# Moving a head's square and its last three elementwise steps to GpSimd in a graph attention kernel

### What does this kernel compute?

```python
h = jnp.maximum(_layernorm(x, axis=-1), 0.0)                        # x: 8 x 2048 x 256
h = jnp.einsum('bnd,hde->bhne', h, W)                               # 4 heads of 64
e_src = jnp.einsum('bhne,hte->bhtn', h, a_src)
e_dst = jnp.einsum('bhne,hte->bhtn', h, a_dst)
for t in range(n_types):
    mask = (node_adj == t + 1)[:, None]                             # adj: 8 x 2048 x 2048, 0 or 1
    weight = weight + mask * (e_src[..., t, :, None] + e_dst[..., t, None, :])
weight = jax.nn.leaky_relu(weight, negative_slope=0.01)
weight = jnp.where(node_adj[:, None] == 0, NEG, weight)
attention = jax.nn.softmax(weight, axis=-1)
dst = jnp.einsum('bhij,bhje->bhie', attention, h) + bias[None, :, None, :]
out = jax.nn.relu(dst) + h
mu, var = out.mean(axis=-1, keepdims=True), out.var(axis=-1, keepdims=True)
out = (out - mu) / jnp.sqrt(var + EPS) * ln_gamma[None, :, None, :] + ln_beta[None, :, None, :]
return x + out.transpose(0, 2, 1, 3).reshape(b, n, hh * e)
```

### What was edited?

Four operations of every head move to GpSimd, each over 128x1024 f32: the square (from ScalarE) and the product with gamma, the addition to y and the addition of beta (from VectorE). GpSimd then does them in the order: the last three of head n-1, the cast for a later unit, the square of head n. VectorE takes the reciprocal and the scale of head n-2 inside turn 0, ahead of its second mask. On ScalarE the first comparison for the next head waits for `others_done` in place of `masks_done`, the copies out of PSUM stand at other places among the 16 comparisons (one ahead of them, then behind numbers 4, 9 and 14), and the square root is that of head n-1 at the end of the window, not of head n-2 near its start.

```diff
--- before.py
+++ after.py
@@ -821,10 +821,29 @@
                     last = nc.gpsimd.memset(lone[i][:], 0.0)
                 last.then_inc(sums_clear, 1)
 
-                for n in range(units - CASTS_AHEAD):
+                def add_to_y(n):
+
+                    h = n % HEADS
+                    pool.wait_ge(scale_done, done(n))
+                    nc.gpsimd.tensor_tensor(scaled[:], scaled[:], row_of_head(gamma_b, h), ALU.mult
+                                            ).then_inc(gamma_done, 1)
+                    if h == 0:
+                        pool.wait_ge(x_loaded, 16 * done(n // HEADS))
+                    cols = y[:, :, h * HEAD_DIM:(h + 1) * HEAD_DIM]
+                    pool.wait_ge(gamma_done, done(n))
+                    nc.gpsimd.tensor_tensor(cols, cols, scaled[:], ALU.add).then_inc(y_added, 1)
+                    pool.wait_ge(y_added, done(n))
+                    nc.gpsimd.tensor_tensor(cols, cols, row_of_head(beta_b, h), ALU.add
+                                            ).then_inc(y_done, 1)
+
+                for n in range(heads):
                     if n > 0:
-                        pool.wait_ge(centred, done(n - 1))
-                    cast_unit(nc, pool, adj_rows, edge_dram, edge_cast, n + CASTS_AHEAD, n % 2)
+                        add_to_y(n - 1)
+                    if n + CASTS_AHEAD < units:
+                        cast_unit(nc, pool, adj_rows, edge_dram, edge_cast, n + CASTS_AHEAD, n % 2)
+                    pool.wait_ge(centred, done(n))
+                    nc.gpsimd.tensor_tensor(scaled[:], o[:], o[:], ALU.mult).then_inc(squared, 1)
+                add_to_y(heads - 1)
 
             @block.sync
             def _(sp):
@@ -912,8 +931,7 @@
                     if j == 0:
                         act.wait_ge(s_loaded[q], 16 * done(n // 2))
                         act.wait_ge(neg_ready, done(n))
-                    if j % half_tiles == 0:
-                        act.wait_ge(masks_done, done(halves * slots * (n - 1) - halves + j // half_tiles))
+                        act.wait_ge(others_done, done(halves * slots * (n - 1) - 1))
                     one = nc.scalar.activation(of_node(bits[q][:].bitcast(I8), j), s_row[q][:], ACT.Sign,
                                                scale=-1.0, bias=neg_now[q][:, j:j + 1])
                     if j % 4 == 3:
@@ -926,10 +944,6 @@
                     nc.scalar.activation(v_part[u % 2][:], m_ps[u % 2][:, :, COLS:2 * COLS], ACT.Copy
                                          ).then_inc(v_copied, 1)
 
-                def square(n):
-                    act.wait_ge(centred, done(n))
-                    nc.scalar.activation(scaled[:], o[:], ACT.Square).then_inc(squared, 1)
-
                 def head_deviation(n):
                     act.wait_ge(var_done, done(n))
                     nc.scalar.activation(stat[:, 2, :], stat[:, 1, :], ACT.Sqrt, bias=eps[:, 1:2],
@@ -940,21 +954,22 @@
                     n, q = HEADS * b + h, (h + 1) % 2
                     first = isinstance(b, int) and b == 0 and h == 0
                     more = not (last and h == HEADS - 1)
-                    first_two = isinstance(b, int) and b == 0 and h <= 1
                     p = slots * n
+                    if not first:
+                        copy_v(p - 2, slots - 2)
                     if more:
                         take_neg(b + (h + 1) // HEADS, (h + 1) % HEADS, n + 1)
                     for j in range(tiles):
                         if more:
                             compare(n + 1, q, j)
-                        if j == 1 and not first_two:
-                            head_deviation(n - 2)
-                        if j == 3 and not first:
+                        if j == 4 and not first:
                             copy_v(p - 1, slots - 1)
-                        if j in (7, 11, 15):
-                            copy_v(p + j // 4 - 1, j // 4 - 1)
-                        if j == 13 and not first:
-                            square(n - 1)
+                        if j == 9:
+                            copy_v(p, 0)
+                        if j == 14:
+                            copy_v(p + 1, 1)
+                    if not first:
+                        head_deviation(n - 1)
 
                 take_neg(0, 0, 0)
                 for j in range(half_tiles):
@@ -969,9 +984,8 @@
                         head_window(b, h, False)
                 for h in range(HEADS):
                     head_window(batches - 1, h, True)
-                head_deviation(heads - 2)
-                copy_v(passes - 1, slots - 1)
-                square(heads - 1)
+                for u in (slots - 2, slots - 1):
+                    copy_v(passes - slots + u, u)
                 head_deviation(heads - 1)
 
             @block.tensor
@@ -1110,24 +1124,6 @@
                                                    in1=over(stat[:, 3, :]), op0=ALU.mult,
                                                    op1=ALU.mult).then_inc(scale_done, 1)
 
-                def times_gamma(n, b, h):
-                    dve.wait_ge(scale_done, done(n))
-                    nc.vector.tensor_tensor(scaled[:], scaled[:], row_of_head(gamma_b, h), ALU.mult
-                                            ).then_inc(gamma_done, 1)
-
-                def add_to_y(n, b, h):
-                    cols = y[:, :, h * HEAD_DIM:(h + 1) * HEAD_DIM]
-                    if h == 0:
-                        dve.wait_ge(x_loaded, 16 * done(b))
-                    dve.wait_ge(gamma_done, done(n))
-                    nc.vector.tensor_tensor(cols, cols, scaled[:], ALU.add).then_inc(y_added, 1)
-
-                def add_beta(n, h):
-                    cols = y[:, :, h * HEAD_DIM:(h + 1) * HEAD_DIM]
-                    dve.wait_ge(y_added, done(n))
-                    nc.vector.tensor_tensor(cols, cols, row_of_head(beta_b, h), ALU.add
-                                            ).then_inc(y_done, 1)
-
                 def turn(b, h, u):
 
 
@@ -1144,25 +1140,19 @@
                         take_rho(b)
                     if h == 0:
                         dve.wait_ge(at_loaded[u], 16 * done(b))
-                    b2, h2 = b - (h <= 1), (h - 2) % HEADS
                     mask_half(p, n, q, u, 0)
-                    if u == 1 and two_before:
-                        times_gamma(n - 2, b2, h2)
+                    if u == 0 and two_before:
+                        invert_deviation(n - 2)
                     if u >= 2 or before:
                         evacuate(p - 2, bg, ug, hg)
                     mask_half(p, n, q, u, 1)
-                    if u == 2 and two_before:
-                        add_beta(n - 2, h2)
+                    if u == 0 and two_before:
+                        scale(n - 2)
                     other_half(p, u, 0)
                     if u >= 2 or before:
                         fold(p - 2, n if u >= 2 else n - 1, ug)
                     other_half(p, u, 1)
                     check_quarter(p, u, h)
-                    if u == 0 and two_before:
-                        invert_deviation(n - 2)
-                        scale(n - 2)
-                    if u == 1 and two_before:
-                        add_to_y(n - 2, b2, h2)
                     if u == 1 and before:
                         invert_sums(n - 1)
                         weigh(n - 1)
@@ -1185,17 +1175,14 @@
                         for u in range(slots):
                             turn(b, h, u)
                 n = heads - 1
+                invert_deviation(n - 1)
                 evacuate(passes - 2, batches - 1, slots - 2, HEADS - 1)
-                invert_deviation(n - 1)
                 scale(n - 1)
                 fold(passes - 2, n, slots - 2)
-                times_gamma(n - 1, batches - 1, HEADS - 2)
                 evacuate(passes - 1, batches - 1, slots - 1, HEADS - 1)
                 fold(passes - 1, n, slots - 1)
                 invert_sums(n)
-                add_to_y(n - 1, batches - 1, HEADS - 2)
                 weigh(n)
-                add_beta(n - 1, HEADS - 2)
                 add_bias(n, HEADS - 1)
                 relu_add_h(n, batches - 1, HEADS - 1)
                 head_sum(n)
@@ -1203,9 +1190,6 @@
                 variance(n)
                 invert_deviation(n)
                 scale(n)
-                times_gamma(n, batches - 1, HEADS - 1)
-                add_to_y(n, batches - 1, HEADS - 1)
-                add_beta(n, HEADS - 1)
 
 
 def verdict_block(nc, sb, ps, sem, extremes, any_edge, verdict):
```

### Where does the old version spend its time?

The page is one execution under the profiler, slowest core; times in us unless marked ns, Lnnn a source line. Parts: engine busy times, 40 slices in busy tenths (PEclk is TensorE's granted clock), DMA queues, the critical chain, the costliest instruction groups (busy, mean ns, idle before and its releaser), DMA issues. The chain is left out here.

```text
span 1700.1 us, 44098 instructions
## 1 busy us (share of the span) xinstructions
PE 1366.5 (80%) x17836; PEld 1198.6 (71%) x17836; DVE 1528.4 (90%) x2730; ACT 1297.9 (76%) x1265; POOL 173.7 (10%) x180
## 2 busy tenths in 40 slices
PE   3887787724999888799879988898889799889890
PEld 2444444414988888698878877888888698888880
DVE  3888698856899899989989998999899989999994
ACT  2666676738998788888869887888788788878800
POOL 0344354540000000000000000000000000000000
PEclk9889999966999899899989998999899899989995
DMA  6688879798249665956765596759565924444201
GB/s 139 174 241 248 249 212 269 210 297 249 64 89 158 140 161 132 187 128 175 125 126 152 149 156 137 153 131 164 138 181 124 171 102 150 101 102 152 75 2 50
DMA packets 215630, 262.02 MB, mean 154 GB/s; under 512 B 147144, under 2 KB 147536, under 8 KB 204880
## 3 DMA queue, kind: packets, MB, share of 16 engines
q1 hardware_dynamic: 212880, 225.62, 43.8%
q0 software_dynamic: 2560, 33.56, 19.1%
HBM read 253.12 MB, written 106.70 MB: 212 GB/s over the span
## 5 line engine op out<-in xcount | busy, mean ns | idle before, releaser
L992 PE MATMUL m_ps<-uv,mask 128*128 128x130 f16 x8192 | 1026.0, 226 | 82.7 <-DVE other L1034 82.4
L994 PE MATMUL m_ps<-uv,other 128*128 128x130 f16 x8192 | 1025.4, 227 | 1.2 <-issue 1.2
L917 ACT ACTIVATE bits<-s_row,neg_now 128x2048 int8<-128x2048 f32 x504 | 973.3, 1995 | 7.9 <-DMA s_row<-score_cols 4.4
L992 PEld LDWEIGHTS m_ps<-uv,mask 128*128 128x128 fp8e4 x8192 | 829.9, 102 | 115.6 <-issue 115.6
L994 PEld LDWEIGHTS m_ps<-uv,other 128*128 128x128 fp8e4 x8192 | 825.2, 101 | 0.4 <-issue 0.4
L1028 DVE TENSOR_TENSOR mask<-bits,at 128x1024 int32<-128x1024 int32 x256 | 310.8, 1215 | 17.1 <-PE m_ps L994 11.4
L1034 DVE TENSOR_TENSOR other<-mask,at 128x1024 int32<-128x1024 int32 x256 | 311.0, 1215 | 0.0
L986 PE MATMUL m_ps<-lone,eps_row 1*128 1x260 f16 x512 | 81.6, 279 | 122.7 <-DMA lone<-h_sum 50.8
L1051 DVE SCALAR_TENSOR_TENSOR parts<-m_ps,rho_now,v_part 128x130 f32<-128x130 f32 x512 | 144.2, 343 | 32.8 <-ACT v_part L926 32.7
L340 POOL TENSOR_TENSOR tables<-whole,tables 128x520 f16<-128x520 f32 x128 | 154.1, 1207 | 185.9 <-ACT tables L465 185.2
L508 PE MATMUL h_ps<-wx,normed_t 128*128 128x296 f32 x512 | 155.5, 452 | 21.1 <-DVE score L600 21.1
(11 more groups left out here) (77 smaller groups left out, 989.7 us busy)
## 6 DMA issues: line engine op xcount, KB each, us to landing
uv_rows<-tables SPq DMA_DIRECT2D x32, 1040.0 KB, 8.4
uv<-uv_rows SPq DMA_DIRECT2D x32, 1040.0 KB
edge_pairs<-adj_dram POOLq DMA_DIRECT2D x32, 1024.0 KB, 13.9
s_row<-score_cols SPq DMA_DIRECT2D x32, 1024.0 KB, 7.4
h_rows<-haug SPq DMA_DIRECT2D x8, 2080.0 KB
h_own<-h_rows SPq DMA_DIRECT2D x8, 2080.0 KB, 18.4
xt<-x_dram SPq DMA_DIRECT2D x8, 2048.0 KB, 19.4
y<-x_dram SPq DMA_DIRECT2D x8, 2048.0 KB, 19.2
```

The lines of the kernel that those rows point to most:

```text
L917: one = nc.scalar.activation(of_node(bits[q][:].bitcast(I8), j), s_row[q][:], ACT.Sign, scale=-1.0, bias=neg_now[q][:, j:j + 1])
L992: nc.tensor.matmul(sums[:, it, 0:COLS], tile_of(mask[u % 2], j, it), uv[q][:, j, 0:COLS], start=False, stop=False)
L994: last = nc.tensor.matmul(sums[:, it, COLS:2 * COLS], tile_of(other[u % 2], j, it), uv[q][:, j, COLS:2 * COLS], start=False, stop=j == til ...
```

### How fast was the old version?

| | |
|---|---|
| time, median of 3 (lowest, highest) | 1701.95 us (1701.81, 1702.54) |
| profiled execution, own time / span | 1701.95 us / 1700.1 us |
| VectorE (DVE) busy | 1528.4 us, 90% |
| TensorE (PE) busy | 1366.5 us, 80% |
| ScalarE (ACT) busy | 1297.9 us, 76% |
| GpSimd (POOL) busy | 173.7 us, 10% |
| L917, bits by ScalarE | x504, 973.3 us, 1995 ns each |
| L931, square by ScalarE | x32, 33.8 us, 1056 ns each |
| L340, subtraction by GpSimd in the first stage, 128x520 | x128, 154.1 us, 1207 ns each |

### Did it help?

The kernel now needs 3.8% more time.

The changed kernel takes 1764.62 us (median of 4 runs, 1763.53 to 1770.02) against 1701.88 us before: ratio 1.0375, 95% interval 1.0353 to 1.0396.

A forecast was written before the change was run, and what follows sets the result against it. VectorE was taken to bound the heads: -3.4 us relief plus 7.2 to 9.0 blocking, less up to 1 us absorbed by idle time, gave about +3.9 us a head, 125 us over 32 heads: 1828 us, range 1770 to 1885.

The forecast's parts named there:

- VectorE bounds the heads: Second stage: VectorE is the limit, busy 627 of 650 us against TensorE 564 and ScalarE 552; a head costs 39.8 us.
- The relief, three times 1.14 us a head: Heads: three 128x1024 operations leave VectorE, 1.14 us each, saving 3.4 us a head or 109 us in 32 heads.
- GpSimd's own time, 2.2 us an operation, 9.0 us a head: Heads: GpSimd's four added 128x1024 operations take about 2.2 us each, scaled from its 128x520 subtraction of 1.14 us.
- The blocking, 7.2 to 9.0 us a head: Heads: GpSimd's operations shut VectorE's two-SBUF-input operations out for 7.2 to 9.0 us a head.
- only a fifth of GpSimd's time: Heads: only PSUM evacuations, reductions and reciprocals, about a fifth of a head, can hide GpSimd.
- one multiplication of the first stage: A two-SBUF-input multiplication that met a running GpSimd operation lasted 1.38 us against 0.42, read as full blocking.
- waits for the later copies: Heads: waits for later copies out of PSUM would eat part of a gain of up to 109 us; no size given.
- Blocking that falls into idle time, up to 1 us a head: Heads: some blocking falls into idle time that exists already, taking up to 1 us a head off the cost.
- The last head's chain, 3 x 1.1 + 1.2 = 4.5 us: Last head: the chain adds a few us, three times 1.1 us more and the square 1.2 us more.

### Why the direction was right and the size wrong

**Main cause.** The kernel went from 1701.9 to 1764.6 us mainly because GpSimd's four operations of a head read SBUF and hold up VectorE, the engine that sets the pace. VectorE's masks and XORs, which have two SBUF inputs, went from 1215 ns on average to 1436 and 1467 ns, 125 us in all with the folds (the additions of the two parts of a product), while the three operations taken off VectorE were worth 109 us. With memsets in place of the four operations, which read nothing, masks and XORs were back at 1214 and 1216 ns and the kernel took 1694.9 us, 70 us less; it was not the whole 125, because VectorE's wait for ScalarE's copies grew by 60 us, from 85.9 to 146.3. The second cause is ScalarE's new order, by which VectorE waits 85.9 us for copies out of PSUM instead of 32.7. With that order but nothing moved to GpSimd, and the square behind the last comparison, the kernel was 2.75% slower (1745.7 us).

**VectorE bounds the heads: right.** It was busy 627 of 650 us before and 611 after; of the 39 idle after, 37 were spent waiting for ScalarE's copies.

**The relief, three times 1.14 us a head: right.** With GpSimd writing only and ScalarE's old order, all else as changed, the kernel took 1604.7 us against 1698.7 of the kernel before beside it: the moved work is worth 94 us when little eats it, near the 109 of the sum.

**GpSimd's own time, 2.2 us an operation, 9.0 us a head: right.** Unhindered at the end of the kernel the four took 1.89, 2.34, 2.34 and 2.34 us, 8.9 together.

**The blocking, 7.2 to 9.0 us a head: wrong, this is the step that failed.** It was 3.9 us on average (125 / 32). The forecast let only a fifth of GpSimd's time hide, by the share of VectorE's work that doesn't use two SBUF inputs, as if GpSimd began at any moment. It doesn't. In a head read from the trace of the changed kernel, the product with gamma let pass the rest of one XOR, a fold, another XOR, a check and a mask and was 6.50 us long in all where it needs 2.34; it ran when VectorE stood still. The addition to y began together with the evacuations, VectorE's operations out of PSUM, and ran under them for 1.05 us. Of 8.9 us a head, 3.9 blocked VectorE and 5.0 were hidden. By the Trainium skill, SBUF — State Buffer, "Who interferes with whom", the shared port pair is an exclusive lock, and the order of issue decides who blocks. The full block agrees with the trace (a 1.21 us XOR lasted 3.37), the order by issue doesn't: of the five operations of VectorE that went ahead of the product with gamma, four started after it. Here the measurement decides. By the same section a VectorE instruction with two SBUF inputs doesn't contend with a GpSimd instruction that only writes; the run with memsets agrees (1214 and 1216 ns).

The forecast took full blocking from one multiplication of the first stage, which lasted 1.38 us for 0.42. The groups of that line in the same trace say less:

```profile
L610 DVE SCALAR_TENSOR_TENSOR whole<-haug,u_exp 128x260 f32<-128x260 f32 x128 | 77.7, 607 | 0.0
L610 DVE SCALAR_TENSOR_TENSOR whole<-haug,v_exp 128x260 f32<-128x260 f32 x128 | 60.7, 474 | 0.0
```

Against 420 ns these means are 187 and 54 ns longer, 31 us in all, beside 154 us of GpSimd's subtractions. A block by a running operation was real, but only a fifth of GpSimd's time there came back as longer multiplications. That stage is no measure of the heads, as VectorE has more idle time and more work with one SBUF input in it, but a single row showed how long a block can be and not how often it happens.

**What the sum left out: ScalarE's order.** The forecast named waits for the later copies only as something that would eat part of a gain. They were 53 us more than before. ScalarE takes the square root of a head only after that head's variance, at the end of its window, then puts five comparisons of 1.9 us each ahead of the copy that VectorE wants next; the copy was done 2.3 us after VectorE was ready, in all but the first and last heads.

**Blocking that falls into idle time, up to 1 us a head: right in size.** Before, an ordinary head took 38.4 us and the seven heads with a change of batch 34 us more together, nearly all of it waits; after, an ordinary head took 41.2 us and these seven 2 us more. The longer heads absorbed 32 us, 1.0 us a head. So an ordinary head became 2.8 us longer (-3.4, +4.0 blocked, +2.3 wait for the copy), more than the 1.9 us of the average over 32 heads.

**The last head's chain, 3 x 1.1 + 1.2 = 4.5 us: right.** It became 4.2 us longer. But the forecast of 1828 us is 1702 + 125 and next to nothing of it.

**Why the two costs don't add.** With ScalarE's old order, the move to GpSimd cost 3.1% (1753.5 us); ScalarE's order alone cost 2.75%, both together 3.75%. The wait for the copy is the gap in which the product with gamma runs free: with that wait gone (13.8 us in all), a further operation, the 0.42 us fold, was held for 2.16 us a head, blocking rose from 125 to 184 us, and the time fell by only 11 us. With the three copies each one comparison earlier, 59 us less waiting bought 15 us. Conversely, with nothing read by GpSimd, the same order of ScalarE cost 86 us (1694.9 us, ratio 0.9966, against 1604.7 us, ratio 0.9458). There it is a loop of its own: 21.1 us of ScalarE from the variance to the copy behind the tenth comparison, then 18.0 us of VectorE to the next variance, 39.2 us for an ordinary head, which before took 38.4. So even relocated work that costs nothing won 0.3%.

The two errors had opposite signs. A head was forecast at -3.4 + 7.3 = +3.9 us; on average it was -3.4 + 3.9 + 1.7 (copies) - 0.3 (masks' waits) = +1.9 us. With the blocking as measured and nothing for the copies, the same sum would have given about +0.5 us a head. That the forecast came as near as it did is luck in this part.

Not settled: why a waiting GpSimd operation gets in right after a VectorE operation that had itself been held (beta ran between a mask and an XOR that otherwise follow each other at once), but not between operations that weren't. The heads read in three traces, of the changed kernel and of those with ScalarE's old order and with earlier copies, show it so; no run varied it.

### What carries over to other kernels?

Work moved from VectorE to GpSimd has to be priced by what it blocks, not only by what it takes off: here 3.4 us a head were taken off and 3.9 (in ScalarE's old order 5.8) us blocked, and of what was run on GpSimd only the memsets, which read nothing, held up nothing. Look in the timeline for where GpSimd's operation can get in; here it was hidden under VectorE's waits and its operations from PSUM, so that taking away such a wait won little. An in-order engine that feeds the bottleneck (the copies) should not be made to wait for the bottleneck's last result of a round: follow the loop through both engines and add it up before moving the wait. And read the length of a head where it is ordinary and where it is not: an average of both hid a wait of 2.3 us in every head behind waits that went away in every fourth.

### What did the runs show of the hardware that was not expected?

- A GpSimd operation with SBUF inputs waits behind a train of VectorE operations with two SBUF inputs, 4 us here (6.50 us against 2.34), though most of them start later; it got in at idle time of VectorE in the changed kernel, and at the first evacuation from PSUM with ScalarE's old order.
- With ScalarE's old order, once in, three GpSimd operations in a row each held exactly one VectorE operation: 2.35 us for the mask (1.21), 3.38 for the XOR (1.21), 2.58 for the fold (0.42), taking turns.
- GpSimd memsets over 128x1024 f32 took 954 ns and left VectorE's two-input operations at 1214 to 1216 ns.
